# Slots dealt four partitions apart, and column lists made in two levels, in a graph attention layer

## The diff under test

After every second step VectorE picks the 32 largest of the 128 winners of that pair of steps (`shortlist`). At a unit's end the list is picked from four shortlists, 128 candidates. The merge brings shortlists together instead of winners, waits for the last shortlist, and is issued behind the first signs of the next step. When slots are doubled, each half of 32 is dealt out so that neighbours in the list lie four partitions apart. A third column in `full` checks that no shortlist ran over.

```diff
@@ -19,6 +19,8 @@
 SUB = 512
 SEGS = 8
 SLOTS = P // 2
+SLOT_STEP = 8
+SHORT = 32
 PAIRS = 8
 GROUP_COLS = 2
 OCTET = 8
@@ -150,7 +152,8 @@
         row_bit = sb("row_bit", [P, 2, PAIRS, BITS], I32)
         bit_mask = sb("bit_mask", [P, BITS], I32)
         winners = sb("winners", [P, OCTET, SEGS * 8])
-        merged = sb("merged", [P, OCTET * SEGS * 8])
+        shortlists = sb("shortlists", [P, OCTET // 2, SHORT])
+        remaining = sb("remaining", [P, OCTET // 2 * SHORT])
         slots = sb("slots", [P, SLOTS])
         slots_twice = sb("slots_twice", [P, 2, SLOTS])
         words = sb("words", [P, TILES * PAIRS], I32)
@@ -167,7 +170,7 @@
         result = sb("result", [P, 2, D])
         recip = sb("recip", [P, 2])
         density = sb("density", [P, TILES])
-        full = sb("full", [P, 2, len(units)])
+        full = sb("full", [P, 3, len(units)])
         stats = sb("stats", [P, 2, BLOCK * BATCH, 6])
         mean_var = sb("mean_var", [P, 2, BLOCK * BATCH, 2])
         std = sb("std", [P, 2, BLOCK * BATCH])
@@ -243,6 +246,7 @@
         result_ready = sem("result_ready")
         out_stored = [sem(f"out_stored{i}") for i in range(2)]
         list_order = sem("list_order")
+        shortlisted = sem("shortlisted")
         s1_order = sem("s1_order")
         logits_order = sem("logits_order")
         finish_order = sem("finish_order")
@@ -588,19 +592,19 @@
             def merge(i):
 
                 u = units[i]
-                pe.wait_ge(keys_taken, u.final + 1)
+                pe.wait_ge(shortlisted, (u.final + 1) // 2)
                 if i > 0:
                     pe.wait_ge(index_ready, i)
-                wide = u.n * SEGS * 8
+                wide = u.n // 2 * SHORT
                 for part in range(u.split):
                     last = nc.tensor.matmul(lists_ps[0:u.groups, part * wide:(part + 1) * wide],
                                             ident[:, part * u.groups:(part + 1) * u.groups],
-                                            winners[:, 0:u.n, :].rearrange("p o c -> p (o c)"),
+                                            shortlists[:, 0:u.n // 2, :].rearrange("p o c -> p (o c)"),
                                             start=True, stop=True)
                 last.then_inc(parts_merged, 1)
 
             def turn_slots(i):
-                pe.wait_ge(slots_ready, i + 1)
+                pe.wait_ge(slots_ready, GROUP_COLS * (i + 1))
                 rows = slice(0, units[i].groups)
                 nc.tensor.transpose(lists_ps[:, rows], slots_twice[rows, :, :].rearrange("p a c -> p (a c)"),
                                     ident[rows, rows]).then_inc(slots_turned, 1)
@@ -631,8 +635,6 @@
             pe.wait_ge(scaled_ready, OCTET)
             pe.wait_ge(column_ready, 1)
             for k in range(last_step + 1):
-                if k - 1 in number and units[number[k - 1]].split > 1:
-                    merge(number[k - 1])
                 if k < STEPS:
                     number_columns(k, unit_of_step[k])
                 for c in range(CHUNKS):
@@ -649,6 +651,8 @@
                         spread_s1(0)
                     if c == 0 and k - 2 in number and number[k - 2] < len(units) - 1:
                         turn_slots(number[k - 2])
+                    if c == 0 and k - 1 in number and units[number[k - 1]].split > 1:
+                        merge(number[k - 1])
                     if c == 1:
                         for t in tiles(k - 1):
                             weigh(t)
@@ -760,26 +764,43 @@
                     last = nc.vector.max(winners[:, k - u.first, s * 8:(s + 1) * 8], by_seg[:, s, :])
                 last.then_inc(keys_taken, 1)
 
+            def pick(top, taken, left, order):
+
+                rounds = top.shape[1] // 8
+                for r in range(rounds):
+                    picked = nc.vector.max(top[:, 8 * r:8 * r + 8], taken)
+                    if r < rounds - 1:
+                        order.link(picked)
+                        order.link(nc.vector.match_replace(left, top[:, 8 * r:8 * r + 8], taken, TAKEN))
+                        taken = left
+                return picked
+
+            def shortlist(k, u, order):
+                j = (k - u.first) // 2
+                dve.wait_ge(keys_taken, k + 1)
+                pick(shortlists[:, j, :], winners[:, 2 * j:2 * j + 2, :].rearrange("p o c -> p (o c)"), remaining[:, :],
+                     order).then_inc(shortlisted, 1)
+
             def list_unit(i, order):
                 u = units[i]
                 rows = slice(0, u.groups)
+                pairs = u.n // 2
                 own = winners[:, 0:u.n, :].rearrange("p o c -> p (o c)")
                 top = slots[rows, :]
-                dve.wait_ge(keys_taken, u.final + 1)
+                dve.wait_ge(shortlisted, (u.final + 1) // 2)
                 nc.vector.reduce_max(full[:, 0, i:i + 1], own.rearrange("p (n e) -> p n e", e=8)[:, :, 7], AX)
-                taken, left = own, own
+                nc.vector.reduce_max(full[:, 2, i:i + 1], shortlists[:, 0:pairs, SHORT - 1], AX)
+                taken = shortlists[:, :, :].rearrange("p o c -> p (o c)")
                 if u.split > 1:
                     dve.wait_ge(parts_merged, sum(v.split > 1 for v in units[:i + 1]))
-                    taken, left = lists_ps[rows, :], merged[rows, :]
-                for r in range(SLOTS // 8):
-                    order.link(nc.vector.max(top[:, 8 * r:8 * r + 8], taken))
-                    if r < SLOTS // 8 - 1:
-                        order.link(nc.vector.match_replace(left, top[:, 8 * r:8 * r + 8], taken, TAKEN))
-                        taken = left
+                    taken = lists_ps[rows, 0:OCTET // 2 * SHORT]
+                order.link(pick(top, taken, remaining[rows, :], order))
                 nc.vector.tensor_copy(full[rows, 1, i:i + 1], top[:, SLOTS - 1:SLOTS])
-                nc.vector.tensor_scalar(
-                    slots_twice[rows, :, :], top.rearrange("p (o c) -> p o c", o=1).broadcast_to([u.groups, 2, SLOTS]),
-                    MIDDLE * N, None, ALU.add).then_inc(slots_ready, 1)
+                for g in range(GROUP_COLS):
+                    nc.vector.tensor_scalar(
+                        slots_twice[rows, g, :].rearrange("p (h e r) -> p h r e", h=2, e=SLOT_STEP),
+                        top.rearrange("p (h r e) -> p h r e", h=2, e=SLOT_STEP),
+                        MIDDLE * N, None, ALU.add).then_inc(slots_ready, 1)
 
             def place_unit(i, order):
                 u = units[i]
@@ -923,6 +944,8 @@
                 for t in tiles(k + 1):
                     if t % OCTET == 0 and t > 0:
                         take_s1(t // OCTET)
+                if k < STEPS and (k - unit_of_step[k].first) % 2 == 1:
+                    shortlist(k, unit_of_step[k], listing)
                 if k in number:
                     list_unit(number[k], listing)
                     if k == HEAD - 1:
```

## What the kernel has to compute

```python
h = jnp.maximum(_layernorm(x, axis=-1), 0.0)
# _L0_gnn_ref(h, adj, W1, b1, a1, a2, b2), ALPHA = 0.2:
h = inp @ W1 + b1
e = jax.nn.leaky_relu((h @ a1)[:, None] + (h @ a2)[None, :] + b2, ALPHA)
attention = jnp.where(adj > 0, e, jnp.float32(-1000000000000.0))
attention = jax.nn.softmax(attention, axis=1)
h_prime = attention @ h
return jax.nn.elu(h_prime)
# x + that
```

## The kernel as it stood

| | before |
|---|---|
| profiled execution | 978.46 us, span 976.7 us |
| TensorE matmul / VectorE / ScalarE / GpSimd busy | 71% / 53% / 61% / 56% |
| VectorE busy, tenths, slices 1 to 6 of 40 | 8 6 6 6 7 6 |
| DMA busy, tenths, slices 1, 2 to 37, 38 to 40 | 8, all 9, 3 2 1 |
| moved by DMA | 337.09 MB |
| chain that ended last | DMA 36%, VectorE 22%, TensorE 15%, issue 9%, ScalarE 9%, GpSimd 7% |

### Its profile

How to read it: one execution, slowest core, us unless ns; L and a number is a source line. 1 busy time by engine, 2 the same in 40 slices (tenths; PEclk the granted TensorE clock), 3 DMA queues, 4 the chain that set the end, 5 groups by cost and what they waited for, 6 DMA issues and landing times.

```text
span 976.7 us, 9893 instructions
## 1 busy us (share of the span) xinstructions
PE 689.6 (71%) x2613; PEld 408.7 (42%) x2654; DVE 514.7 (53%) x1926; ACT 600.4 (61%) x498; POOL 549.2 (56%) x557
## 2 busy tenths in 40 slices
PE   1788786675867687668767768676787777777554
PEld 0555563243533354335434534243353433345343
DVE  8667666332472337322751346463734557777752
ACT  0666565776767667666775666666566666567411
POOL 2111111477637772777167743777777575777762
PEclk9999998786977887778887877998987897898777
DMA  8999999999999999999999999999999999999321
GB/s 300 322 344 362 361 359 361 391 390 373 382 358 394 391 387 371 382 375 367 369 372 392 369 369 356 394 374 359 365 329 375 349 378 364 367 371 373 99 62 47
DMA packets 115336, 337.09 MB, mean 345 GB/s; under 512 B 20084, under 2 KB 37351, under 8 KB 115280
## 3 DMA queue, kind: packets, MB, share of 16 engines
q1 hardware_dynamic: 78928, 277.50, 76.4%
q0 software_dynamic: 27136, 50.57, 15.8%
q10 hardware_dynamic: 9216, 8.39, 2.5%
HBM read 344.85 MB, written 16.81 MB: 370 GB/s over the span
## 4 chain that ended last, share of the span: by engine, by line
DMA 36%; DVE 22%; PE 15%; issue 9%; ACT 9%; POOL 7%; SPq 0%; POOLq 0%; ACTq 0%; DVEq 0%
DMA adj_sb<-adj 35%; PE ps L624 8%; ACT signs L471 8%; POOL gathered L454 7%; DVE slots L775 6%; PE ps L584 4%; DVE winners L760 3%; DVE winners L777 3%; DVE merged L777 3%; PE ps L561 2%; DMA gathered<-table,index 1%; DVE stats L672 1%; DVE exp_out L842 1%; DVE gathered L700 1%; DVE weights L825 0%
## 5 line engine op out<-in xcount | busy, mean ns | idle before, releaser
L454 POOL DMA_INDIRECT gathered<-table,index x512 | 518.3, 1012 | 269.7 <-issue 150.7
L471 ACT ACTIVATE signs<-adj_sb,below 128x2048 bf16<-128x2048 int32 x256 | 508.9, 1999 | 193.4 <-DMA adj_sb<-adj 190.7
L584 PE MATMUL ps<-signs,scaled 128*128 128x512 bf16 (+2 forms) x996 | 289.9, 430 | 211.5 <-ACT signs L471 209.1
L624 PE MATMUL ps<-gathered,weights 128*128 128x258 f32 x1024 | 286.4, 443 | 20.6 <-DVE weights L825 14.6
L624 PEld LDWEIGHTS ps<-gathered,weights 128*128 128x128 f32 x1024 | 229.7, 228 | 87.2 <-DVE weights L825 33.8
L584 PEld LDWEIGHTS ps<-signs,scaled 128*128 128x128 bf16 (+2 forms) x1024 | 94.3, 107 | 371.2 <-ACT signs L471 272.0
L760 DVE MAX8 winners<-ps 128x8 f32<-128x128 f32 x512 | 107.6, 283 | 190.5 <-PE ps L584 190.4
L806 DVE TENSOR_TENSOR logits<-s_spread,gathered 128x64 f32<-128x64 f32 x64 | 14.3, 223 | 168.2 <-DMA gathered<-table,index 167.7
L442 POOL DMA_DIRECT2D table<-gathered x32 | 23.5, 735 | 117.7 <-DVE s_cols L704 117.7
L506 ACT ACTIVATE relu_out<-ps,recip 128x256 f32<-128x256 f32 x64 | 29.9, 468 | 59.3 <-DVE recip L835 59.2
L561 PE MATMUL ps<-w_ext,gathered 128*128 128x258 f32 x256 | 63.9, 393 | 0.4 <-DVE s_cols L704 0.2
(11 more groups left out here) (89 smaller groups left out, 380.8 us busy)
## 6 DMA issues: line engine op xcount, KB each, us to landing
adj_sb<-adj SPq DMA_DIRECT2D x256, 1024.0 KB, 15.2
table<-gathered POOLq DMA_DIRECT2D x32, 257.0 KB, 8.1
x_sb<-x SPq DMA_DIRECT2D x16, 512.0 KB, 12.6
gathered<-table,index POOLq DMA_INDIRECT x512, 5.7
out<-result ACTq DMA_DIRECT2D x64, 128.0 KB, 6.4
w_ext<-L_gnn_W SPq DMA_DIRECT2D x1, 256.0 KB, 3.7
bound<-L_gnn_a SPq DMA_DIRECT2D x2, 128.0 KB, 6.5
w_ext<-L_gnn_b SPq DMA_DIRECT2D x1, 128.0 KB, 4.0
```

The source lines that it names most:

```text
L454: pool.indirect_dma_start(out=gathered[:, t % RING, q, 0:ROW], out_offset=None, in_=table, in_offset=bass.IndirectOffsetOnAxis(ap=index[:, ...
L471: nc.scalar.activation(signs[:, n % SIGN_RING, :, :], adj_sb[:, n % ADJ_RING, :, :], ACT.Sign, bias=below[:, :]).then_inc(signs_done, 1)
L584: last = nc.tensor.matmul(sums[k % 2][rows, cols], scaled[:, at, 0:u.groups], signs[:, n % SIGN_RING, t, cols], start=False, stop=(at == u ...
L624: last = nc.tensor.matmul(out_ps[q], weights[:, q, i, :], gathered[:, t % RING, i, :], start=(i == 0), stop=(i == PAIRS - 1))
```

## Expected

Bound by the adjacency stream to about 900 us, then by waits through VectorE's lists; 2.6 us from the last list and as much from the one before, about 5 us together, dealing nothing: 970.4 us, range 964.5 to 975.5.

## On the chip

New time over old: 0.9612, so faster.

The changed kernel takes 938.39 us (four runs, 937.09 to 938.89) against 975.97 us for the kernel before in the same comparison: ratio 0.9612, 95% interval 0.9587 to 0.9637, so 37.6 us less. The predicted 970.4 us, and its range down to 964.5 us, lie far above.

A forecast was written before the change was run, and what follows sets the result against it.

The forecast's parts named there:

- The step that failed: Dealing of the slots: changes no bytes, lower half of the slots stays as full; counted as nothing.
- The adjacency stream as the limit: Up to about 900 us the adjacency stream bounds the kernel; ScalarE waits 190.7 us for adj_sb.
- less listing there buys almost nothing: Up to about 900 us, under the adjacency stream, shorter listing work gains almost nothing.
- 90% busy or more: DMA engines' busy share in every slice from the second to the 37th, given as sign of the stream bound.
- The size of the new lists: VectorE, 128 candidates: 0.69 us a round, list 5.1 us, shortlist 2.35 us; with merge about 8.7 for 11.2 us.
- What they save: At the end, some 2.6 us from the last list and as much from the one before; together about 5 us.
- the list before the last one: On the chain through weights and TensorE's sums; gives as much as the last's 2.6 us if last loads have landed.
- That GpSimd would set no limit: Last unit's gathers: POOL's gathers also start earlier, so its 3.91 us of idle time is no lid.
- The way to a slower kernel: 2.35 us in every second projection step and TensorE held before the merge delay loads: 979 us; slower 0.09.

## Afterwards

### Why the prediction was wrong

**Main cause: balance among the DMA engines, which the prediction counted as nothing.** The kernel lives from a stream of 268 MB of adjacency beside 42 MB of gathered rows. One gather serves two groups of eight rows of adj, one in each half of 64 partitions. A group fills 39.9 of its 64 slots on average, and in list order these lie on partitions 0 to 39 of its half. The packets show that a gather travels in blocks of four partitions: counts of empty blocks worked out from the adjacency (5,796 before, 2,150 after) are the trace's counts of 16-byte packets. Take blocks 32 partitions apart in a half to share an engine: then the rows of slots 32 to 39 fall on engines that already carry full blocks, and the fullest of 16 engines gets 3,818 of 40,873 rows, the emptiest 1,939. Dealt four apart they spread to between 2,322 and 2,782.

A load is done when its slowest part is: in the changed kernel the 16 completion signals of the last load came between 870.10 and 879.15 us, and ScalarE took it at 879.17. Before, 14 of a load's 16 signals came within 3.3 us (median) and the last after 9.1; with the dealing alone all 16 came within 4.5. So overloaded engines hold the stream back: it ran at about 375 GB/s before and runs at about 390 after. With the dealing alone the kernel took 946.53 us, 0.9689 of before; with the lists alone 971.66 us, 0.9930. With neighbours in the list eight partitions apart in place of four, the same packets but the full blocks on every second engine, it took 977.29 us against 938.39, and half of a load's signals came late. The size of this step fits roughly: 1,036 rows more on the fullest engine are 1.07 MB, an estimated 5% of the 21 MB that an engine moves on average (337.09 MB over 16), and the last signs came 4% later (917.13 us with the lists alone, 881.17 with the dealing added).

The Trainium skill states this sharing of blocks for a transfer to 128 partitions ("DMA: Bandwidth & Descriptors", The descriptor swizzle). The runs agree with it, in the times and in the numbers of late signals.

**The step that failed** was "The dealing changes no bytes, and the lower half of the slots stays as full as it was. I count nothing for it." Both statements in it are true. What doesn't follow is the nothing. How full slots 0 to 31 are does not settle what an engine carries: as the runs bear out, blocks of slots 0 to 31 and of 32 to 63 share engines, and the few filled slots of the upper half are what the dealing spreads. The part counted as nothing gave 30 of the 37.6 us.

**The adjacency stream as the limit** up to some 900 us was right, and ScalarE still waits 188.9 us for it. That less listing there buys almost nothing held as well: with the lists alone the last signs ended at 917.13 us, against 917.40 before. But engines "90% busy or more" did not mean that the stream could run no faster. The mean busy share was 1.01 to 1.02 in the stretch from 300 to 700 us before and 1.03 after, at 375 to 377 and 390 to 394 GB/s. It is a sum of packet times, and these stretch: four-row packets of the gather queue took 190 ns on average before and 176 after, 4,096-byte packets of the adjacency's queue 174.5 and 171.5.

**The size of the new lists** was right: a round of 0.69 us (888.48 to 889.18 us is 0.70), and 8.4 us for shortlist, merge and list against an estimated 8.7. **What they save** was forecast as about 5 us. Alone they saved 0.70% (0.48 to 0.92%), 4.7 to 9.0 us; on top of the dealing 946.53 - 938.39 = 8.1 us. The profiles of these two differ by 7.6 us, in two parts. The last signs end 4.2 us earlier (885.33 to 881.17), since ScalarE, whose exponents stand ahead of them, no longer waits 5.37 us for a VectorE that is at its long list. The tail behind them shrinks by 3.4 us (59.17 to 55.73). The prediction counted the list before the last one for half of its 5 us, if the last loads had landed by then. With the dealing alone they had, by 877.19 us for signs that began at 883.33, and that part gave 4.2 us. In the old order they had not: with the lists alone the last load landed at 915.11 us, and the signs ended only 0.3 us earlier than before.

**That GpSimd would set no limit**, because it had stood idle 3.91 us ahead of its last gathers, was wrong. In the changed kernel the last unit's indices are ready at 895.91 us, but its first gather starts at 898.53 (fifteen gathers of 1.30 us ahead of the last, at 918.13): GpSimd is still busy with the unit before, with pauses of 0.3 us only. About 2.6 us of the earlier index are lost there.

**The way to a slower kernel** that the prediction named, shortlists in the projection and TensorE's wait for the merge delaying the loads by more than the end gains, did not come true: with the lists alone the kernel was not slower. A small delay is not excluded. The last load landed at 915.11 us with the lists alone against 913.46 before, and at 879.15 in the changed kernel against 877.19 with the dealing alone; these are single profiles, and the runs of the kernel before lie up to 8 us apart.

**Still open:** whether the overloaded thing is the DMA engine itself or the partitions it writes to, as blocks and engines go together in all these kernels; why the loss isn't proportional, since the order with neighbours eight apart has 4,093 rows on its fullest engine and ended the stream only 2.4 us later than the order with 3,818; and which part of a load still comes late in the changed kernel, where one signal of the 16 comes 7.8 us after the first.

### What to carry to other kernels

For a gather with empty slots beside a saturated stream, count the rows of each DMA engine by the partition blocks it serves, not the bytes in all; if the filled slots are packed to one side, reorder them so that every engine gets about the same number, which here cost one extra small VectorE instruction per unit and gave 3%. The completion signals of one load can show the imbalance: how many come late, and how long after the first. A mean DMA share of 1.0 does not say that the bytes move as fast as they can. Shorten a serial list where nothing else hides it, at the end of the stream, and then look which queue, here GpSimd's gathers, has become the next limit.

### What the runs showed of the hardware

The DMA share of a stretch hides imbalance: it read 1.01 with neighbours eight partitions apart, from 300 to 700 us at 371 and 369 GB/s, and 1.03 in the changed kernel at 394 and 390. Packets on lightly loaded engines seem to take longer too. With neighbours eight apart one-row packets of the gather queue took 73 ns on average and two-row packets 148 ns, against 50 and 93 ns in the changed kernel, with the same numbers of each (4,036 and 1,751); if blocks 32 partitions apart share an engine, most of them then lie on the emptier ones. Each load of 1 MB raised its semaphore 16 times, and the kernel waits for all 16, so the last decides when it can be used. A block of four slots with every index out of bounds is not free either, though nearly so: it still sends a packet of 16 B, 11 ns.
